# First stage: the bound of the values made by a ScalarE sum, and the staged queries in two buffers

**Trace summary.** How to read it: one execution, slowest core, us unless ns; L and a number is a source line. 1 busy time by engine, 2 the same in 40 slices (tenths; PEclk the granted TensorE clock), 3 DMA queues, 4 the chain that set the end, 5 groups by cost and what they waited for, 6 DMA issues and landing times.

```text
span 2174.5 us, 24662 instructions
## 1 busy us (share of the span) xinstructions
PE 2119.9 (97%) x9736; PEld 975.4 (45%) x9736; DVE 1334.8 (61%) x1596; ACT 618.0 (28%) x768; POOL 143.4 (7%) x107
## 2 busy tenths in 40 slices
PE   8888999999999999999999999999899999999998
PEld 5444444444444444444444444444344444444443
DVE  4996866556656655655655655665478555555553
ACT  3667542333332332242333233333122100000000
POOL 0232000000000000000000000001365000000000
PEclk9998999999999999999999999999999999999999
DMA  6766454354354345345345335434899999999994
GB/s 218 259 233 244 130 139 123 94 133 120 87 125 136 87 116 145 87 106 154 87 103 142 102 92 132 123 87 114 234 275 228 247 260 263 265 265 266 266 267 123
DMA packets 531049, 362.87 MB, mean 167 GB/s; under 512 B 470336, under 2 KB 470336, under 8 KB 522304
## 3 DMA queue, kind: packets, MB, share of 16 engines
q1 hardware_dynamic: 531008, 362.33, 60.4%
HBM read 209.20 MB, written 35.65 MB: 113 GB/s over the span
## 4 chain that ended last, share of the span: by engine, by line
PE 65%; issue 24%; DVE 6%; DMA 2%; ACT 2%; POOL 1%; SPq 1%; DVEq 0%; POOLq 0%; ACTq 0%
PE ps L723 29%; PE ps L703 29%; PE ps L742 5%; PE ps L596 1%; DMA q_scr<-work_region 1%; PE ps L603 1%; DVE work_region L1086 1%; DVE key_region L1186 1%; POOL work_region L550 1%; SPq L440 1%; DMA work_region<-o_scr 1%; DVE work_region L1206 0%; DVE stats L1054 0%; DVE value_region L1191 0%; DMA work_region<-work_region 0%
## 5 line engine op out<-in xcount | busy, mean ns | idle before, releaser
L723 PE MATMUL ps<-key_region,work_region 128*128 128x512 f16 x3072 | 671.8, 380 | 4.0 <-DVE work_region L1241 3.4
L703 PE MATMUL ps<-value_region,work_region 128*128 128x512 f16 x3072 | 670.0, 380 | 2.0 <-DVE work_region L1271 2.0
L723 PEld LDWEIGHTS ps<-key_region,work_region 128*128 128x128 f16 x3072 | 301.0, 98 | 367.7 <-DVE work_region L1241 4.3
L703 PEld LDWEIGHTS ps<-value_region,work_region 128*128 128x128 f16 x3072 | 300.8, 98 | 366.2 <-DVE work_region L1271 2.5
L786 PE MATMUL ps<-key_region,value_region 128*128 128x512 f16 x2048 | 442.2, 379 | 0.0
L942 ACT ACTIVATE work_region<-work_region 128x1024 f32<-128x1024 f32 x128 | 135.2, 1057 | 652.0 <-DVE work_region L1241 647.1
L1212 DVE TENSOR_TENSOR work_region<-work_region 128x1024 f16<-128x1024 f32 x128 | 156.8, 1225 | 254.0 <-ACT work_region L962 254.0
L786 PEld LDWEIGHTS ps<-key_region,value_region 128*128 128x128 bf16 x2048 | 200.3, 98 | 241.7
L1241 DVE SCALAR_TENSOR_TENSOR work_region<-ps,r_s,work_region 128x512 f32<-128x512 f32 x256 | 190.7, 747 | 179.5 <-PE ps L723 179.0
L950 ACT ACTIVATE work_region<-work_region,nbias,sc 128x1024 f32<-128x1024 f32 x128 | 158.5, 1238 | 129.5 <-DVE nbias L1261 128.8
L1206 DVE TENSOR_TENSOR work_region<-work_region 128x1024 f32<-128x1024 f32 x128 | 157.8, 1233 | 4.4
(11 more groups left out here) (123 smaller groups left out, 988.4 us busy)
## 6 DMA issues: line engine op xcount, KB each, us to landing
work_region<-in_adj_dram SPq DMA_DIRECT2D x64, 2048.0 KB, 8.3
work_region<-in_L_gnn_value_dram SPq DMA_DIRECT2D x16, 1024.0 KB, 5.4
work_region<-in_x_dram SPq DMA_DIRECT2D x11, 1024.0 KB, 7.8
value_region<-in_L_gnn_key_dram SPq DMA_DIRECT2D x8, 1024.0 KB, 9.5
q_scr<-work_region SPq DMA_DIRECT2D x8, 1024.0 KB, 5.3
work_region<-q_scr SPq DMA_DIRECT2D x32, 256.0 KB, 8.2
o_scr<-work_region SPq DMA_DIRECT2D x32, 256.0 KB, 8.3
work_region<-o_scr SPq DMA_DIRECT2D x8, 1024.0 KB, 5.7
```

The source lines that it names most:

```text
L703: last = pe.matmul(bank(6), pT[m][:, lh * (SC // P) + k, :], VV[:, (SC // P) * m + k, rh, :], start=(m == 0 and k == 0 and i == 0), stop=( ...
L723: last = pe.matmul(bank(n % 4), qT[s[1]][:, lh, a, :], KT[:, rh, a, n * D:(n + 1) * D], start=(i == 0), stop=(i == 3 * DB - 1))
```

**Old kernel.**

| | before |
|---|---|
| device time, median of 3 runs (lowest to highest) | 2175.04 us (2173.1 to 2176.54) |
| profiled execution: its own time / its span | 2176.25 us / 2174.5 us |
| busy over the span: PE, DVE, ACT, POOL | 97%, 61%, 28%, 7% |
| 101 to 116 us: PE, DVE, ACT busy; granted PE clock | 13.86, 14.86, 10.14 us; 0.89 |
| 162 to 194 us: PE, DVE, ACT busy; granted PE clock | 22.78, 15.81, 20.09 us; 0.79 |
| ACT line 867 idle for the store `q_scr<-work_region`, 60 to 200 us | 31.5 us in 7 waits, the longest 5.7 us |
| first score matmul of attention (line 723) | starts at 192.74 us |

**Task.**

```python
h = relu(layernorm(x))
q = h @ Wq.T + bq;  k = key @ Wk.T + bk;  v = value @ Wv.T + bv
s = (q @ k.T) / 4096 ** 0.5 * adj
s = where(abs(s) < 1e-5, -1e9, s)
x = x + (softmax(s) @ v) @ Wm.T + bm
h = relu(layernorm(x))
x = x + adj @ (h @ weight) + bias
```

**Change tried.** The second half of `scans`, a maximum of magnitudes by VectorE, is gone. ScalarE instead makes the sum of the magnitudes of each partition's 2048 values, which is at least their maximum, with `bound_values`. It stands behind the relu of the turned group in a step. The staged queries get a second buffer at 64 KB of the work region, where the staged W2 lies too; each buffer has a semaphore of its own for its stores. Before ScalarE writes the staged W2, it now waits for all stores from the first buffer.

```diff
+        junk_v = view(R, 56, 4, BF16).rearrange("p (s d) -> p s d", s=GT)
-        qst = view(R, 32, 8, F16).rearrange("p (s h a n) -> p s h a n", s=GT, h=2, a=DB)
+        qst = [view(R, kb, 8, F16).rearrange("p (s h a n) -> p s h a n", s=GT, h=2, a=DB) for kb in (64, 32)]
...
-            def store_queries(k):
+            def store_queries(k, b):
                 sp.wait_ge(q_hi, DB * (k + 1))
                 sp.wait_ge(q_lo, DB * (k + 1))
                 sp.dma_start(q_scr[bass.ds(k * GT, GT)].rearrange("s p m -> p s m"),
-                             qst.rearrange("p s h a n -> p s (h a n)")).then_inc(q_stored, 16)
+                             qst[b].rearrange("p s h a n -> p s (h a n)")).then_inc(q_stored[b], 16)
...
+            def bound_values(a):
+
+                k = idx(a)
+                act.wait_ge(vscan_in, 16 * k + 16)
+                act.activation(junk_v, value_scan, ACT.Abs, accum_out=kmx[:, 1, bass.ds(k, 1)]).then_inc(value_scanned, 1)
+
             early = {1: (0, 0), 3 * DB: (0, 1)}
             for n, home in enumerate(homes):
+                if n == 3 * DB:
+                    bound_values((0, 0))
...
                 if o == 0:
-                    wait_from(act, q_stored, 16 * k)
+                    wait_from(act, q_stored[d[1]], 16 * d[0])
...
             def query_step(a, g, d):
                 if g:
                     upper_h(g)
+                if a and (ahead_in_loop(a) or a[1]):
+                    bound_values(a)
                 if d:
                     query(d, 0)
...
             act.wait_ge(scales_made, 2)
+            act.wait_ge(q_stored[0], 16 * NG // 2)
             for w, g, staged in ((w232, G_W2, w2hl), (w1_s, G_W1, w1hl)):
                 act.activation(staged[:, :, 0, :], w, ACT.Copy, scale=col(g)).then_inc(weight_hi, 1)
...
                 dve.tensor_reduce(kmx[:, 0, bass.ds(k, 1)], key32[:, bass.ds(k * GT, GT), :], AX_XY, ALU.max,
                                   apply_absolute_value=True).then_inc(key_scanned, 1)
-                dve.wait_ge(vscan_in, 16 * k + 16)
-                dve.tensor_reduce(kmx[:, 1, bass.ds(k, 1)], value_scan, AX_XY, ALU.max,
-                                  apply_absolute_value=True).then_inc(value_scanned, 1)
```

More of the change, by code:

```diff
@@ L209, in program @@
             "var_made", "std_made", "xn_made", "h_hi", "h_lo", "r_made")]
-        hT_made, q_product, q32_made, q_hi, q_lo, q_stored = [sem(n) for n in (
-            "hT_made", "q_product", "q32_made", "q_hi", "q_lo", "q_stored")]
+        hT_made, q_product, q32_made, q_hi, q_lo = [sem(n) for n in (
+            "hT_made", "q_product", "q32_made", "q_hi", "q_lo")]
+        q_stored = [sem(f"q_stored{b}") for b in range(2)]
         value_loaded = [sem(f"value_loaded{b}") for b in range(4)]
@@ L349, in _ @@
                 group_loads(2 * j + 1, 1)
-                store_queries(2 * j - 2)
+                store_queries(2 * j - 2, 0)
                 group_loads(2 * j + 2, 0)
-                store_queries(2 * j - 1)
+                store_queries(2 * j - 1, 1)
             group_loads(NG - 1, 1)
-            store_queries(NG - 4)
-            store_queries(NG - 3)
+            store_queries(NG - 4, 0)
+            store_queries(NG - 3, 1)
             def load_values(g):
@@ L364, in _ @@
             sp.dma_start(tt[0], adj[rows(0), :]).then_inc(adj_in[0], 16)
-            store_queries(NG - 2)
+            store_queries(NG - 2, 0)
             for n, (home, staged, stored) in enumerate(((w2_scr, w2hl, w2_stored), (w1_scr, w1hl, w1_stored))):
@@ L370, in _ @@
             sp.wait_ge(w2_stored, 16)
-            sp.wait_ge(q_stored, 16 * (NG - 1))
+            sp.wait_ge(q_stored[0], 16)
             sp.dma_start(qT[0], q_scr[0].rearrange("p (h a n) -> p h a n", h=2, a=DB)).then_inc(q_in[0], 16)
@@ L374, in _ @@
             load_values(1)
-            store_queries(NG - 1)
-            sp.wait_ge(q_stored, 16 * NG)
+            store_queries(NG - 1, 1)
+            for b in range(2):
+                sp.wait_ge(q_stored[b], 16 * NG // 2)
             for g in range(2, NG):
@@ L549, in query_step @@
                         pool.wait_ge(q_hi, DB * idx(d) + o + 1)
-                        pool.tensor_tensor(qst[:, :, 1, o, :], q32[:, o % 2, :].rearrange("p (s n) -> p s n", s=GT),
-                                           qst[:, :, 0, o, :], ALU.subtract).then_inc(q_lo, 1)
+                        pool.tensor_tensor(qst[d[1]][:, :, 1, o, :], q32[:, o % 2, :].rearrange("p (s n) -> p s n", s=GT),
+                                           qst[d[1]][:, :, 0, o, :], ALU.subtract).then_inc(q_lo, 1)
             pair = group_steps(query_step)
@@ L865, in query @@
                 if o == 0:
-                    wait_from(act, q_stored, 16 * k)
-                act.copy(qst[:, :, 0, o, :], q32[:, o % 2, :].rearrange("p (s n) -> p s n", s=GT)).then_inc(q_hi, 1)
+                    wait_from(act, q_stored[d[1]], 16 * d[0])
+                act.copy(qst[d[1]][:, :, 0, o, :], q32[:, o % 2, :].rearrange("p (s n) -> p s n", s=GT)).then_inc(q_hi, 1)
             def ahead_in_loop(a):
```

**Forecast.** The prediction took VectorE, busy 14.86 of 15 us, to bound the first stage. About 10 us gained there less 5 us for the late weight split left about 5 us: 2170 us, range 2164 to 2176.

**Outcome.** Change in run time: -0.23%.

| | before | after |
|---|---|---|
| device time, median of 12 runs each (lowest to highest) | 2174.13 us (2170.53 to 2176.54) | 2169.02 us (2167.19 to 2172.6) |
| profiled execution: its own time / its span | 2176.25 / 2174.5 us | 2167.19 / 2165.4 us |
| 101 to 116 us: PE, DVE, ACT busy; granted PE clock | 13.86, 14.86, 10.14 us; 0.89 | 14.64, 13.91, 13.55 us; 1.00 |
| 162 to 194 us: PE, DVE, ACT busy; granted PE clock | 22.78, 15.81, 20.09 us; 0.79 | 23.16, 19.92, 23.27 us; 0.75 |
| ACT idle for the store of the queries, 60 to 200 us | 31.5 us in 7 waits | 5.7 us in one wait |

The ratio is 0.9977, with a 95% interval of 0.997 to 0.9985: the kernel gained 5.1 us, about 0.23%.

What follows compares the result with a forecast made beforehand.

Steps and rivals of the forecast that it cites:

- The stage gains about 10 us: First stage: the first group's second scan, 2.2 us, and six steps shorter by about 1.3 us gain about 10 us.
- A step falls by 1.3 us: First-stage step: without VectorE's 2.28 us scan, row terms still await ScalarE's normalised group, so about 1.3 us is saved.
- The first group's second scan is worth its full 2.2 us: Start of the first stage: taking the first group's value scan off VectorE saves its full 2.2 us.
- ScalarE has room for the pass: First-stage step: ScalarE, busy 10.14 of 15 us, can take a pass of some 2 us.
- The second buffer is worth little: First stage: it removes ScalarE's 31.5 us of store waits, but these delay VectorE by a few tenths at most.
- The late weight split costs 5 us: End of the first stage: the split awaits group 6's store, moving everything behind it and attention's start back about 5 us.
- Attention and what follows are untouched: After the first stage: attention and everything behind it were claimed to be untouched by the change.
- The case named as slower: First stage: TensorE at clock 0.89 holds steps near 15 us, late split costs 5 us: 2179 us; chance of slower 0.10.

**Why the prediction was right, and where a step of it missed.**

The kernel became 5.1 us faster, 2174.13 to 2169.02 us (ratio 0.9977, 0.997 to 0.9985); 2170 us was predicted. The cause of the gain: in the first stage, which goes through the input in 8 groups, one a step, VectorE's scan of the values and the single buffer of the staged queries held the step together, each with a loop of about 15 us. Only with both gone did it fall, from 15.4 us (mean of two traces of the kernel before) to 13.3 us. A kernel with the scan alone moved took 2174.47 us (ratio 1.0008), one with the second buffer alone 2176.22 us (1.001); together they gain. Then a wait at the end of the stage gives back about half of what the steps gained: the staged W2 shares memory with the first query buffer, so the split of the weights waits 5.7 us for a store. The prediction had the sum and the late split right. It had the second buffer wrong, and the gain of a step and of the stage's start came out right together only because two misses nearly cancelled.

- **The stage gains about 10 us: right in sum.** From the last copy of the products of the weights, near 50 us, to the moment when the maxima of keys and values are reduced at the stage's end, the mean of two traces of the kernel before is 107.96 us, and of the two traces with the whole change in the stage 97.10 us: 10.9 us.
- **A step falls by 1.3 us, since the row terms (VectorE's sums over the normalised rows) must wait for the normalised group: the mechanism was right, the size was not.** VectorE does wait 0.83 us for ScalarE there. But five of the steps fell by 2.1 us each. The scan with its overlap gives about 1.4 us (2.2 us from one scan's start to what followed it, less 0.83). The term that was put at nothing is the length of the row terms: over these five steps one takes 926 ns on average instead of 1159, four a step, so 0.9 us. What is left, 0.1 to 0.2 us the other way, lies in waits for the root and in small operations. The root (ScalarE's part of the layernorm) cost VectorE 1.0 and 0.6 us of waiting over the five steps in two traces of the kernel before, and 1.2 us after. The groups of the five steps, before (69.19 to 147.02 us) and after (66.80 to 133.25 us):

```profile
L1086 DVE SCALAR_TENSOR_TENSOR work_region<-work_region 128x512 bf16<-128x512 f32 x20 | 22.1, 1159 | 0.0
L1097 DVE SCALAR_TENSOR_TENSOR work_region<-work_region 128x512 bf16<-128x512 f32 x20 | 17.4, 926 | 4.1 <-ACT work_region L838 4.1
```

- **Why the row terms became shorter: they fell beside less of GpSimd's work.** This is read from the timelines; no run moved the row terms alone. In the kernel before, two of the four in a step took about 1.65 us each, both beside GpSimd's splits of the queries, and the other two 0.68 us. After the scan is gone they start earlier against the splits (in one step at 96.25 us, with the splits from 97.50 us on; before at 105.62 us, with the splits from 105.60 us on), and one of the four takes 1.65 us. With the scan alone moved the mean over five steps is 925 ns, with the buffer alone 1161 ns, so the shortening goes with the moved scan and not with the buffer. The Trainium skill, in "SBUF — State Buffer", section "Who interferes with whom", has VectorE and GpSimd share one pair of ports to that memory, as a lock that one of them holds for a whole instruction; the same page, in "SBUF: two separate sides", counts among the operations that need it a VectorE operation with two inputs in that memory, as the row terms are, when it meets a GpSimd operation that reads the memory, as the splits do. These traces agree with that in the durations, 0.68 against 1.65 us; the lock itself no trace shows.
- **The first group's second scan is worth its full 2.2 us: this step failed.** A scan of values stood between the key scans of groups 1 and 2, and this interval grew, from 12.85 to 13.66 us (14.03 in a second trace of the same stage). ScalarE must have the values of group 2 for its sum from about 56 us on, where VectorE in the kernel before scanned them at 71.38 us. It stands in line for them 6.0 us, with the root behind it, and VectorE waits 2.3 us for that root. The scan of group 0's values, which lies ahead of the last copy of the weight products, brought nothing clear of scatter either: that copy came at 48.77, 51.02 and 51.92 us with this scan moved, and at 51.98, 51.16 and 50.99 us without. These rows of the changed kernel's timeline show the waits:

```profile
62.09 1.91 ACT L844 ACTIVATE work_region<-work_region 128x2048 bf16<-128x2048 f32 x1 [6.04 <-DMA work_region<-in_L_gnn_value_dram]
...
65.32 0.20 ACT L833 ACTIVATE rs<-mv 128x4 f32<-128x4 f32 x1
...
65.56 0.18 DVE L1081 RECIPROCAL rs<-rs 128x4 f32<-128x4 f32 x1 [2.30 <-ACT rs L833]
```

  The miss of 3 us here and the gain of 0.8 us more than predicted in each of five steps nearly cancelled (the last interval gave the 1.3 us of a step as predicted), and so the sum came out. That part of the hit is luck.
- **ScalarE has room for the pass: right.** It was busy 10.1 us of a step of 15 to 16 us, and is busy 12.1 us of 13.5 us over four steps after.
- **The second buffer is worth little, as ScalarE's waits delay VectorE by tenths only: true of the kernel before, wrong of the changed one.** Alone it takes the step from 15.4 us (15.57 and 15.24 in two traces) to 14.85 us. But without it the moved scan brings nothing: with the scan alone moved the steps stay at 15.2 us, and VectorE waits 11.9 us for roots that stand behind the store of the queries. The prediction read how little the second loop delayed VectorE in the kernel before (a wait of 0.42 us in one step), and did not ask what that loop would hold once the first was shorter.
- **The late weight split costs 5 us, all of it at the start of attention: right.** From the maxima to the first scores it is 35.8 us before (mean of two traces) and 41.45 us after, 5.7 us more. With the queries of group 6, for whose store the split waits, staged in other memory it is 36.28 us, 5.2 us less, and the kernel took 2164.14 us (ratio 0.9959, 0.9945 to 0.9973). With the second buffer alone, where the split waits 5.73 us as well, it is 39.55 us, only 3.8 us more than before; where the other 2 us lie was not traced.
- **Attention and what follows are untouched: right.** From the first scores to the end of the span the traces of before and after have 1978.3 us each.
- **The case named as slower, TensorE holding the step near 15 us: it did not hold it there, but it is now close.** Over four steps after the change, 79.3 to 133.2 us, TensorE is busy 53.29 of 53.9 us, at a granted clock of 1.00, that is at 2.4 GHz. Part of this is work left over from the step before: 205 matmuls of the query product instead of the 192 of four steps. In the step from 106.4 us the 64 matmuls took 12.64 of 13.00 us. So what is taken off VectorE next could bring 0.3 to 0.7 us a step there, an estimate from 13.3 us less the 12.64 to 12.99 us of these rows. The granted clock did not set the step in the kernel before: a step at 1.00 took 15.97 us, one at 0.89 took 15.00 us. At 0.89, though, the 64 matmuls took 13.87 us, longer than a step of the changed kernel. In both traces of the changed stage these four steps had 1.00, so what a lower clock throughout would make of them no run shows. From the windows before, then after (us, then busy us and instructions of PE, PEld, DVE, ACT, POOL, then PE clock, DMA share, GB/s):

```profile
85.26:101.23 15.97, 12.99 (x64) 6.35 (x64) 15.41 (x28) 10.14 (x17) 4.86 (x4) 1.00 0.76 271
101.23:116.23 15.00, 13.87 (x64) 7.95 (x64) 14.85 (x28) 10.14 (x17) 5.61 (x4) 0.89 0.71 239
106.40:119.40 13.00, 12.64 (x64) 6.22 (x63) 12.02 (x27) 12.19 (x20) 5.56 (x4) 1.00 0.91 314
sum 53.90, PE 53.29 PEld 26.61 DVE 48.87 ACT 48.46 POOL 22.09; mean PE 13.32 PEld 6.65 DVE 12.22 ACT 12.11 POOL 5.52
```

**What to carry to other kernels.**

When a stage runs in a loop of several engines, look for every chain that closes within a step, and write down the length of each. A change that shortens the longest gains only as far as the next one, and a small wait seen before tells how near that one is, not how much it will cost. Two changes that bring nothing alone can bring 5 us together, so try the pair before either is dropped. And where a new buffer borrows memory, check the last user of it on either side: here the borrowed 8 KB a partition gave back about half of what the steps gained (5.7 of 10.9 us), and another free place returned most of it.

**What the runs showed that was not expected.**

- Row terms on VectorE took 0.68 us alone and about 1.65 us beside GpSimd's split of the queries, and with the scan of 2.3 us gone ahead of them the four of a step became 0.9 us shorter. Of two row terms of the kernel before that start almost with a split, one took 0.68 us (105.62 against 105.60 us) and one 1.67 us (89.65 against 89.62 us), and why they differ stays open.
- GpSimd's reduction over partitions, which makes the shared maxima, shows 0.39 us in the trace, but the next instruction of that engine starts 10.0 us after its end in the changed kernel ("issue"), and 9.6 to 10.2 us after it in all six traces. The queries of group 6 stand behind it, and ScalarE waits 14.9 us for them in the changed kernel, 9.6 us in the one before. This is now ScalarE's longest wait at the end of the stage, and no run moved it.
- The first part of the stage, up to the last copy of the weight products, ended between 48.8 and 52.0 us over six executions, with no order by kernel. For a change of 5 us one profiled pair is not enough: landmarks have to be counted from a point that both kernels share.
